# Projecting the first q from split operands in one 256-column piece, with Wk's split moved later

### What is the reference?

```python
S, DM, H, KVH, HD, REP = 1024, 256, 16, 4, 128, 4        # one sequence, x is (1, 1024, 256) f32
q = (x @ Wq.T).reshape(1, S, H, HD).transpose(0, 2, 1, 3)
k = (x @ Wk.T).reshape(1, S, KVH, HD).transpose(0, 2, 1, 3)
v = (x @ Wv.T).reshape(1, S, KVH, HD).transpose(0, 2, 1, 3)
q = q * cos + _rotate_half(q) * sin                      # rotary tables
k = k * cos + _rotate_half(k) * sin
k, v = jnp.repeat(k, REP, axis=1), jnp.repeat(v, REP, axis=1)
qf, kf = jax.nn.elu(q) + 1.0, jax.nn.elu(k) + 1.0
# causal linear attention, position by position:
state = state + kf_s[..., :, None] * v_s[..., None, :]
z = z + kf_s
out_s = einsum('bhe,bhed->bhd', qf_s, state) / (einsum('bhe,bhe->bh', qf_s, z)[..., None] + 1e-6)
x = _layernorm(x + out @ Wo.T)
# gated FFN, hidden size 682, with ternary weights w1q, w3q, w2q
g = jax.nn.silu(x @ w1q.T) * (x @ w3q.T)
x = _layernorm(x + g @ w2q.T)
```

### What was edited?

The first q (unit 1) is no longer projected from raw f32 operands in two chunks of 128 positions; it is projected from the split operands, all 256 positions at once, in three passes over heads and halves of the contraction: high weight x low x, high weight x high x, and last low weight x high x, so that POOL's low part of the weight is needed only for the last third. ACT swaps the halves of the whole unit at once, DVE multiplies all of it by cos at once, and POOL multiplies by sin still in two chunks. The chunks of q take their exponentials into the two PSUM banks of the first k, behind k's own. Wk's split, which nothing needs before the second pair, moves from the head of ACT's and POOL's programs to the end of what stands ahead of slot 0: on ACT behind the two copies of the turned k, on POOL behind unit 2's product by sin.

```diff
--- before.py
+++ after.py
@@ -157,8 +157,8 @@
         sum_ps = ps[:, 2, 0:6]
 
 
-        def chunk_ps(u, c):
-            return ps[:, 6 * u + c, :].rearrange("p (r t) -> p r t", r=REP)
+        def chunk_ps(c):
+            return ps[:, c, :].rearrange("p (r t) -> p r t", r=REP)
 
         def unit_ps(u):
             b = {1: 6, 2: 4}.get(u, 0)
@@ -194,7 +194,7 @@
 
         p_u = sem("unit_projected")
         p_v = sem("v_projected")
-        p_u0 = [sem(f"first_chunk_projected{u}") for u in range(2)]
+        p_u0 = sem("first_k_chunk_projected")
         p_kn = sem("k_natural_ready")
         p_sc = sem("scores_ready")
         p_o = sem("attended")
@@ -211,7 +211,6 @@
         a_sh = sem("unit_halves_swapped")
         a_ex = sem("exp_ready")
 
-        a_sh0 = sem("first_q_chunk_swapped")
         a_ex0 = [sem(f"first_chunk_exp_ready{u}") for u in range(2)]
         a_qh = sem("q_high_split")
         a_kh = sem("kt_high_split")
@@ -229,7 +228,7 @@
         v_x = sem("x_low_split")
         v_w = sem("weight_low_split_by_dve")
         v_sin = sem("first_unit_times_sin")
-        v_cos0 = [sem(f"first_chunk_times_cos{u}") for u in range(2)]
+        v_cos0 = sem("first_k_chunk_times_cos")
         v_ro0 = [sem(f"first_chunk_rotated{u}") for u in range(2)]
         v_qf0 = [sem(f"first_chunk_feature_ready{u}") for u in range(2)]
         v_cos = sem("unit_times_cos")
@@ -287,8 +286,8 @@
 
         K, Q0, Q1, Q2, V, Q3 = range(6)
         SLOT = {K: 0, Q0: 1, V: 2, Q1: 3, Q2: 4, Q3: 5, 6: 6, 7: 3, 8: 4, 9: 5}
-        HIGH = [K, Q0, Q1, Q2, Q3, 7, 8, V, 9, 6]
-        BY_POOL = [K, Q0, Q1, Q2, Q3, 7, 8, 9]
+        HIGH = [Q0, Q1, Q2, Q3, K, 7, 8, V, 9, 6]
+        BY_POOL = [Q0, Q1, Q2, Q3, K, 7, 8, 9]
         BY_DVE = [V, 6]
         PIECE_OF_UNIT = [K, Q0, Q1, Q2, Q3]
 
@@ -414,21 +413,35 @@
 
         @block.tensor
         def _(pe):
-            def project_raw(u):
+            def project_first_k():
                 pe.wait_ge(s_xt[0], 16)
-                if u:
-                    loaded(pe, Q0)
                 for c in range(2):
                     for k in range(KT):
-                        if u == 0 and c == 0:
+                        if c == 0:
                             pe.wait_ge(s_k[k], 16)
                         for h in range(REP):
 
-                            last = nc.tensor.matmul(chunk_ps(u, c)[:, h, :],
-                                                    raw_piece(PIECE_OF_UNIT[u])[:, k, h * P:(h + 1) * P],
+                            last = nc.tensor.matmul(chunk_ps(c)[:, h, :],
+                                                    raw_piece(K)[:, k, h * P:(h + 1) * P],
                                                     xt[0][:, k, chunk_of(c)], start=(k == 0 and h == 0),
                                                     stop=k == KT - 1, skip_group_check=True)
-                    last.then_inc(p_u if c else p_u0[u], 1)
+                    last.then_inc(p_u if c else p_u0, 1)
+
+            def project_first_q():
+
+                hi, lo = split_piece(Q0)
+                pe.wait_ge(a_w, HIGH.index(Q0) + 1)
+                pe.wait_ge(v_x, 1)
+                for m, (wp, xp) in enumerate([(hi, xc_lo[0]), (hi, xc_hi[0]), (lo, xc_hi[0])]):
+                    if m == 2:
+                        pe.wait_ge(g_w, BY_POOL.index(Q0) + 1)
+                    for h in range(REP):
+                        for k in range(KT):
+
+                            last = nc.tensor.matmul(unit_ps(1)[:, h, :], wp[:, k, h * P:(h + 1) * P], xp[:, k, :],
+                                                    start=(m == 0 and k == 0 and h % 2 == 0),
+                                                    stop=(m == 2 and k == KT - 1), skip_group_check=True)
+                last.then_inc(p_u, 1)
 
             def project(u, a):
                 pair, r = divmod(u, UNITS)
@@ -436,7 +449,7 @@
                     pe.wait_ge(a_x, pair + 1)
                     pe.wait_ge(v_x, pair + 1)
                     if u == 3:
-                        pe.wait_ge(v_qf, 1)
+                        pe.wait_ge(v_qf, 2)
                     elif u > 3:
                         pe.wait_ge(v_cos, u)
                 piece = PIECE_OF_UNIT[r]
@@ -487,10 +500,7 @@
                 pe.wait_ge(v_qf, unit(pair, 0) + 1)
                 if pair == 0:
 
-                    if c:
-                        pe.wait_ge(v_qf, 2)
-                    else:
-                        pe.wait_ge(v_qf0[1], 1)
+                    pe.wait_ge(v_ro, 2)
                 elif c:
                     pe.wait_ge(a_kn, chunk)
                 elif pair >= 2:
@@ -756,8 +766,8 @@
             pe.wait_ge(v_ones, 1)
             for _ in range(WARM_UP):
                 nc.tensor.matmul(ps[:, 7, 0:P], ones[:, :], ones[:, :], start=True, stop=True)
-            project_raw(0)
-            project_raw(1)
+            project_first_k()
+            project_first_q()
             project_v_raw(0)
             project_v_raw(1)
             project(2, 0)
@@ -810,22 +820,21 @@
                 copy(by_sin[u % 2][0:HALF, :, :], unit_ps(u)[HALF:P, :, :])
                 copy(by_sin[u % 2][HALF:P, :, :], unit_ps(u)[0:HALF, :, :]).then_inc(a_sh, 1)
 
-
-            def first_q_swap(c):
-                if c:
-                    act.wait_ge(p_u, 2)
-                else:
-                    act.wait_ge(p_u0[1], 1)
-                cols = chunk_of(c)
-                copy(by_sin[1][0:HALF, :, cols], chunk_ps(1, c)[HALF:P, :, :])
-                copy(by_sin[1][HALF:P, :, cols], chunk_ps(1, c)[0:HALF, :, :]).then_inc(a_sh if c else a_sh0, 1)
+            def first_q_swap():
+                act.wait_ge(p_u, 2)
+                copy(by_sin[1][0:HALF, :, :], unit_ps(1)[HALF:P, :, :])
+                copy(by_sin[1][HALF:P, :, :], unit_ps(1)[0:HALF, :, :]).then_inc(a_sh, 1)
+
 
             def first_exps(u, c):
                 if c:
                     act.wait_ge(v_ro, u + 1)
                 else:
                     act.wait_ge(v_ro0[u], 1)
-                nc.scalar.activation(chunk_ps(u, c), by_cos[u][:, :, chunk_of(c)], ACT.Exp,
+                if u:
+
+                    act.wait_ge(v_qf if c else v_qf0[0], 1)
+                nc.scalar.activation(chunk_ps(c), by_cos[u][:, :, chunk_of(c)], ACT.Exp,
                                      bias=neg_one[:, :]).then_inc(a_ex if c else a_ex0[u], 1)
 
             def exps(u):
@@ -1000,22 +1009,21 @@
             load_first_k(act, 0)
             load_tables(act, 0)
             split_x(0)
-            split_weight(K)
             split_weight(Q0)
             split_weight(Q1)
             first_exps(0, 0)
-            first_q_swap(0)
-            first_q_swap(1)
+            first_q_swap()
+            split_weight(Q2)
+            copy_v(0)
             first_exps(0, 1)
-            copy_v(0)
             first_exps(1, 0)
-            split_weight(Q2)
             copy_v(1)
+            first_exps(1, 1)
             split_weight(Q3)
-            first_exps(1, 1)
             swap_halves(2)
             copy_k(0, at_ps)
             copy_k(1, ps[:, 7, :])
+            split_weight(K)
             exps(2)
             for n in range(SLOTS):
                 slot(n)
@@ -1093,33 +1101,32 @@
                 if c:
                     dve.wait_ge(p_u, 1)
                 else:
-                    dve.wait_ge(p_u0[0], 1)
+                    dve.wait_ge(p_u0, 1)
                     dve.wait_ge(s_cs[0], 16)
                 cols = chunk_of(c)
                 for to, of in ((slice(0, HALF), slice(HALF, P)), (slice(HALF, P), slice(0, HALF))):
-                    last = nc.vector.tensor_tensor(by_sin[0][to, :, cols], chunk_ps(0, c)[of, :, :],
+                    last = nc.vector.tensor_tensor(by_sin[0][to, :, cols], chunk_ps(c)[of, :, :],
                                                    table(0, 1)[to, :, cols], ALU.mult)
                 last.then_inc(v_sin, 1)
 
-            def first_times_cos(u, c):
-                if u == 0:
-                    dve.wait_ge(v_sin, c + 1)
-                elif c:
-                    dve.wait_ge(a_sh, 1)
+            def first_k_times_cos(c):
+                dve.wait_ge(v_sin, c + 1)
+                nc.vector.tensor_tensor(chunk_ps(c), chunk_ps(c), table(0, 0)[:, :, chunk_of(c)],
+                                        ALU.mult).then_inc(v_cos if c else v_cos0, 1)
+
+            def first_q_times_cos():
+                dve.wait_ge(a_sh, 1)
+                nc.vector.tensor_tensor(unit_ps(1), unit_ps(1), table(0, 0), ALU.mult).then_inc(v_cos, 1)
+
+            def first_rotated(u, c):
+                if u:
+                    dve.wait_ge(v_cos, 2)
+                    dve.wait_ge(g_sin if c else g_sin0, 1)
                 else:
-                    dve.wait_ge(a_sh0, 1)
-                nc.vector.tensor_tensor(chunk_ps(u, c), chunk_ps(u, c), table(0, 0)[:, :, chunk_of(c)],
-                                        ALU.mult).then_inc(v_cos if c else v_cos0[u], 1)
-
```

(33 more changed lines are left out.)

### What does the profiler show before the change?

One profiled execution on the slowest core, in us unless ns is written; L12 is line 12 of the kernel. 1 busy time (PEld: TensorE's weight loads), 2 busy tenths in 40 slices (PEclk: granted clock), 3 DMA queues, 4 the chain that ended last, 5 costly groups with the idle time before them and its releaser, 6 DMA issues.

```text
span 266.5 us, 5237 instructions
## 1 busy us (share of the span) xinstructions
PE 258.9 (97%) x1996; PEld 244.4 (92%) x1996; DVE 210.4 (79%) x390; ACT 146.7 (55%) x216; POOL 131.9 (50%) x89
## 2 busy tenths in 40 slices
PE   8999999989999999999999999999999999999992
PEld 7968888979999999999999999999999999999881
DVE  2876969998865979978949699899978859557565
ACT  4695777547454846392833554736264474434751
POOL 0896676704583264448525455194655416213452
PEclk9999999999999999999999999999999999999996
DMA  7944000503900010000000000000000000100102
GB/s 263 405 141 157 0 2 1 160 0 102 333 17 2 0 42 1 2 0 2 0 0 2 1 2 0 5 0 0 2 0 2 0 2 0 41 2 0 43 0 79
DMA packets 5796, 12.10 MB, mean 45 GB/s; under 512 B 546, under 2 KB 2572, under 8 KB 5772
## 3 DMA queue, kind: packets, MB, share of 16 engines
q1 hardware_dynamic: 5340, 11.12, 12.0%
q10 hardware_dynamic: 432, 0.66, 0.7%
HBM read 10.73 MB, written 1.05 MB: 44 GB/s over the span
## 4 chain that ended last, share of the span: by engine, by line
PE 93%; DVE 2%; ACT 2%; issue 1%; POOL 1%; POOLq 0%; ACTq 0%; DVEq 0%
PE ps L451 19%; PE ps L599 16%; PE ps L551 10%; PE ps L553 9%; PE ps L641 6%; PE ps L532 6%; PE ps L572 5%; PE ps L427 3%; PE ps L667 3%; PE ps L481 3%; PE ps L557 2%; PE ps L515 2%; PE ps L463 2%; PE ps L502 1%; PE ps L581 1%
## 5 line engine op out<-in xcount | busy, mean ns | idle before, releaser
L1540 POOL TENSOR_TENSOR by_sin<-by_sin,cos_sin 128x1024 f32<-128x1024 f32 x18 | 43.9, 2439 | 48.9 <-ACT by_sin L794 48.9
L794 ACT ACTIVATE by_sin<-ps 64x1024 f32<-64x1024 f32 (+1 forms) x40 | 39.1, 978 | 30.5 <-PE ps L451 29.6
L1545 POOL TENSOR_TENSOR q_lo<-qf,q_hi 128x512 fp32r<-128x512 f32 x24 | 36.2, 1510 | 30.0 <-ACT q_hi L794 30.0
L553 PE MATMUL ps<-state,qf 128*128 128x129 f32 x224 | 43.3, 275 | 0.0
L451 PE MATMUL ps<-xc_lo,w_hi 128*128 128x256 f32 x144 | 42.9, 298 | 0.0
L451 PE MATMUL ps<-xc_hi,w_lo 128*128 128x256 f32 x144 | 40.6, 282 | 0.0
L451 PE MATMUL ps<-xc_hi,w_hi 128*128 128x256 f32 x144 | 40.6, 282 | 0.0
L1069 DVE TENSOR_TENSOR by_cos<-ps,cos_sin 128x1024 f32<-128x1024 f32 x18 | 22.0, 1222 | 17.9 <-ACT by_sin L794 17.7
L553 PEld LDWEIGHTS ps<-state,qf 128*128 128x128 f32 x224 | 34.0, 192 | 0.0
L599 PE MATMUL ps<-wo_hi,at_lo 128*128 128x256 f32 x116 | 32.9, 284 | 1.0 <-DVE at_lo L1162 1.0
L599 PE MATMUL ps<-wo_lo,at_hi 128*128 128x256 f32 x116 | 32.7, 282 | 0.0
(11 more groups left out here) (159 smaller groups left out, 669.4 us busy)
## 6 DMA issues: line engine op xcount, KB each, us to landing
raw_ffn<-wo_t SPq DMA_DIRECT2D x4, 512.0 KB, 3.3
raw_ffn<-w_t SPq DMA_DIRECT2D x3, 640.0 KB, 4.6
raw_ffn<-w_in SPq DMA_DIRECT2D x3, 512.0 KB, 7.7
xt<-x_t SPq DMA_DIRECT2D x4, 256.0 KB, 6.5
raw<-w_in SPq DMA_DIRECT2D x2, 512.0 KB, 6.1
x_all<-x_seq SPq DMA_DIRECT2D x2, 512.0 KB, 6.4
out<-x_all SPq DMA_DIRECT2D x7, 128.0 KB, 1.7
cos_sin<-tables SPq DMA_DIRECT2D x3, 256.0 KB, 4.5
```

The lines of the kernel that those rows point to most:

```text
L553: last = nc.tensor.matmul(o, qf[(GROUPS * pair + g) % 2][:, h, c * P:(c + 1) * P], state[:, g, 0:VW], start=False, stop=True)
L794: return nc.scalar.activation(out_ap, in_ap, ACT.Copy)
L1540: nc.gpsimd.tensor_tensor(by_sin[u % 2][:, :, :], by_sin[u % 2][:, :, :], sin, ALU.mult).then_inc(g_sin, 1)
L1545: nc.gpsimd.tensor_tensor(q_lo[n % 2][:, :, :], qf[(GROUPS * pair + g) % 2][:, :, c * P:(c + 1) * P], q_hi[n % 2][:, :, :].bitcast(F32), A ...
```

### What were the times without the change?

| what | value |
|---|---|
| time, median of 3 runs | 267.93 us (267.88 to 268.22) |
| the profiled execution's own time | 268.31 us |
| its span in the trace | 266.5 us |
| PE matmul busy | 258.9 us (97%) |
| PE weight load busy | 244.4 us (92%) |
| DVE busy | 210.4 us (79%) |
| ACT busy | 146.7 us (55%) |
| POOL busy | 131.9 us (50%) |
| PE's share of the chain that ended last | 93% |
| TensorE clock granted in the first 36 us | 1.00 in every stretch |

### What was predicted before the run?

PE was taken to bound the start; its 0.6 us gain would vanish in slots 0 and 1. A loss of 1.14 + 0.1 - 0.64 = 0.6 us, plus 0.1 for the mask, gave 267.93 + 0.7 = 268.6 us, range 267.5 to 269.2.

### Did it help?

The kernel now needs 0.78% more time.

| | before | after |
|---|---|---|
| time, median | 268.08 us (267.88 to 268.61) | 269.89 us (269.67 to 270.87) |
| ratio | | 1.0078, 95% interval 1.0060 to 1.0095 |
| the profiled execution's own time | 268.31 us | 270.87 us |
| its span | 266.5 us | 269.1 us |
| PE's share of the chain that ended last | 93% | 82% |

The change makes the kernel 1.8 us slower by the medians. So what the whole kernel gained or lost is taken from the medians, and how long single instructions and waits took from the trace.

The account below looks back on a forecast made before the run.

Parts of the forecast that it names:

- the sum's hold-up: Before slot 0: DVE's sum for unit 2 takes 2.37 us beside POOL's low part of Wk, not 1.23; division 1.14 us later.
- The slack of 0.64 us: At slot 0: the division ended at 26.60 and PE's turn stood at 27.24, so 0.64 us of delay is absorbed.
- The q's new form was to give PE 0.6 us: At the start: 24 projection instructions taking 2.96 us replace q's 32 taking 3.55 us; PE gains 0.6 us.
- the end would not see this gain: Through slots 0 and 1: PE waits until about 27.8 us, so the 0.6 us gained is gone.
- the low part to be in time: At the first q's projection: POOL's low weight part, begun at about 8 us, should be ready in time.
- the turn of q starts in one piece: Before slot 0: q's turn waits for both chunks, so unit 2's product by sin still ends at about 24.3 us.
- slot 1's mask: In slot 1: the mask stands behind the division on DVE and adds 0.1 us to PE's wait.
- later waits give nothing back: Behind slots 0 and 1: PE alone paces the stretch, so the 0.7 us lost stays in the total.

### Why the direction was right and the size wrong

**The main cause: Wk's low part on POOL shuts DVE out of its sum.** The changed kernel takes 269.89 us against 268.08. With only the move of Wk's split, and the first q projected as before, the kernel took 269.54 us against 268.17 for the kernel before, run beside it: 1.37 us of the 1.8. With the whole change kept but Wk's low part cut into four instructions it took 268.58, and with the low part 6.6 us later in POOL's program 268.46. In the trace DVE's sum for unit 2 (two SBUF operands, 128x1024) takes 3.28 us beside the low part and 1.23 without it, and PE waits 1.66 us for the division that stands behind the sum on DVE.

**The step that failed: the sum's hold-up was mis-sized.** The prediction saw that DVE's sum would meet Wk's low part on POOL, and put the price at 1.14 us: in the kernel before, a sum beside POOL had taken 2.37 us, and 1.23 alone, and it took that difference for the price of running together, whenever the two meet. Measured, the hold-up is 3.28 - 1.23 = 2.05 us. The row it was read from had said so. There POOL's product by sin ran from 35.74 to 38.13 us and the sum from 36.84; the sum ended at 39.21, 1.08 us after POOL. In the changed kernel POOL's instruction ended at 27.25 and the sum at 28.34, 1.09 us after it. So the sum isn't slowed down: it stands until POOL's instruction has ended, and then takes about its own time. With Wk's low part later in POOL's program, the sum for unit 3 took 3.19 us and ended at 40.10, again 1.09 us after POOL's product (36.62 to 39.01); with four quarters the sum for unit 2 took 1.66 us and ended 1.08 us after the first quarter. Four meetings, four durations, and the same distance between the ends. The sum of the kernel before had met its product 1.1 us after its start, hence 2.37; in the changed kernel the sum met Wk's low part 0.14 us after its start, hence nearly the whole 2.33 us. The Trainium skill, "SBUF — State Buffer", "SBUF: two separate sides", calls the port pair that DVE and GpSimd share an exclusive lock, which whichever starts first holds for its whole instruction, where a DVE operation has two SBUF inputs and the GpSimd operation reads SBUF. These traces agree, and the four quarters show it best: the sum waited for one quarter only and took 1.66 us.

**The slack of 0.64 us held for the kernel before, and not for the changed one.** The prediction let slot 0's division come 0.64 us later before PE minds. With the move alone, 2.05 - 0.64 = 1.41 us; PE waited 1.30 us there, and the median rose by 1.37. With the q's new form and Wk's low part later in POOL's program, the division ended at 26.90 and PE's turn began at 27.19: 0.29 us of slack were left. In the changed kernel 2.05 - 0.29 = 1.76 us, and PE waited 1.66.

**The q's new form was to give PE 0.6 us, all of it lost again on the way to the division.** The forecast that the end would not see this gain was right, but the new form costs a little of its own: alone, with Wk's split at the head, it made the kernel 0.39 us slower (268.56 against 268.17), and 269.89 against 269.54 with the move says about the same, though from two sets of runs. Three things are read from the traces, none of them priced by itself:
- PE's projection is shorter only if the weight comes in time. From DVE's start on k's first chunk to PE's start on v took 12.55 - 7.39 = 5.16 us before; 12.24 - 7.78 = 4.46 in the kernel with quarters, where PE didn't wait, a gain of 0.70; and 12.72 - 7.01 = 5.71 in the changed kernel, where PE waited for the high part (0.43 us idle) and for the low part (0.30), so that it came 0.55 us later than before. The weight's high part began at 8.08 us there, and at 7.60 and 7.02 in the kernels with the low part later and with quarters, whose programs are the same up to there; the high and the low part, 1.06 and 2.40 us, now follow the weight's arrival on the path. The raw projection needed only the arrival. The prediction took the low part to be in time; it was in one of these three traces. With Wk's low part ahead of it on POOL, PE waited 0.52 us for it.
- From PE's start on v to its start on slot 0's scores took 18.95 - 12.55 = 6.40 us before, and 6.57 or 6.58 in all four kernels with the new form. The q's feature for that slot ended at 19.03 in the changed kernel, 0.26 us before the scores, and long before them, at 16.50, in the kernel before. This was not in the prediction.
- From the same start on v to DVE's sum for unit 2 took 24.29 - 12.55 = 11.74 us before and 24.59 - 12.24 = 12.35 with the new form (Wk's low part later). About half of the 0.61 us is that the turn of q starts in one piece, when all of it is projected: POOL's second product by sin ends 4.85 us after the start on v (17.09 - 12.24) instead of 4.57 (17.12 - 12.55). The other half is a wait of POOL's of 0.29 us for the fourth q piece's high part, which the change put on ACT behind the exponential of q's second chunk. Together they take up most of the 0.70 us, as the prediction had said, though it named only the first.

**The rest of the sum.** The prediction said 268.6, made up of 1.14 + 0.1 - 0.64 + 0.1 = 0.7 us over 267.93. One of the two 0.1 was for slot 1's mask, which stands behind the division on DVE; the other was given no source. From PE's turn to its next scores took 29.69 - 27.24 = 2.45 us before, and 32.19 - 29.48 = 2.71 in the changed kernel, so the stretch with the mask takes 0.26 more. With 2.05 in place of 1.14 the sum gives 1.6 us. The remaining 0.2 or so is not told apart further; it lies within what the new form was measured to cost. That later waits give nothing back was right: the wait near 54 us is of the same 1.0 us in both traces, 2.60 us later.

### What carries over to other kernels?

Free time of an engine is not free for the engine it shares SBUF access with. Before work is moved into an idle gap on POOL, look for DVE instructions of two SBUF operands that start there, and price the meeting by the time that the POOL instruction still has to run, not by a price read from another meeting: compare ends, not durations. A held instruction shows as busy and long, not as idle. If the work has to stand there, cut it: four instructions in place of one gave back 1.31 of 1.8 us at the same place.

The kernel before has such a meeting on PE's path already: the wait of 1.0 us near 54 us stands behind a sum that took 2.37 us (from 51.75), beside POOL's product by sin from 50.65 to 53.04. What it would give to part these two was not tested.

A result needed raw depends on its load alone; one needed split depends on the load and two more engines, and a load that arrives 1 us later, as in one of these traces, then reaches the critical engine.

### What did the runs show of the hardware?

- POOL is held up by DVE just as well: with Wk's low part in four quarters, the first took 0.73 us, and the second, issued while DVE's sum was running, 1.71; it ended 0.59 us after the sum. All four took 3.77 us against 2.33 for the same work in one instruction.
- DVE operations with one operand in PSUM and one in SBUF weren't held up: in the changed kernel the first k's product by cos (128x512) took 0.70 us at 8.43 us, with POOL idle, and 0.69 us at 11.92, begun 0.34 us into an instruction of POOL that ran to 13.95.
- The first q's weight let its high part start at 7.02, 7.60 and 8.08 us in three traces of kernels whose programs are the same up to there.
